# Weighted values in halves, and a dense expert stage on split fp16 products

### Which function is being tuned?

```python
# third: 16-head attention over 154 keys
probs = softmax(einsum('bhqd,bhkd->bhqk', q, k) / sqrt(8))
x = x + (einsum('bhqk,bhkd->bhqd', probs, v) ... ) @ Wo.T + bo

# fourth: 8 experts of width 512, two chosen per token
...                                            # distances to centroids -> top 2 -> comb (tokens x experts)
h = gelu(einsum('bnd,edf->bnef', x, W1) + b1)
y = einsum('bnef,efd->bned', h, W2) + b2
out = einsum('bne,bned->bnd', comb, y)
x = x + out
```

### What was edited?

Second attention: for groups 0 to 3 the products with the "rest" keys and those with the "main" keys become separate calls, placed between single score pairs; the first attention still runs both together. Two of ScalarE's copies move accordingly.

Dense experts: each fp32 output product becomes three fp16 products (high x high, high x low, low x high). ScalarE makes the weights' high part (8 extra activations of 128x512, times 256), VectorE the low part. For each hidden chunk the Gelu is also written as fp16: by a second Gelu from PSUM on ScalarE for 20 chunks, by a copy on VectorE for 12; the low part is a subtraction on VectorE (28 chunks) or GpSimd (4). The hidden products use four banks of PSUM in place of two, the output products start later in the order (`LATE`, `+ 3`), and each output tile signals by itself.

```diff
-LATE = 3
+CHUNKS = EXPERTS * CH
+HIGH_ON_VECTOR = [n for n in range(2 * CH, CHUNKS) if n % 2]
+LOW_ON_POOL = [n for n in range(3 * CH, CHUNKS - CH) if n % CH == CH - 1]
+LATE = 6
...
         def hidden_bank(n):
-            return bank(0 if n % 2 else 5)
+            return bank(n % 4)
+
+        def y_bank(e, t):
+            return bank((7, 4, 5, 0)[t] if e == EXPERTS - 1 else 6 + e % 2)
...
             def gelus(steps):
                 for n in steps:
-                    e, c = divmod(n, CH)
+                    e, at = n // CH, n % (2 * CH)
                     wait(act, h_mm, 0, n + 1)
                     if e >= 2:
-                        wait(act, y_mm, 0, e - 1)
-                    nc.scalar.activation(dense_hidden[:, e % 2, c], hidden_bank(n), ACT.Gelu, bias=eb1[:, n:n + 1],
+                        wait_lows(act, n - 2 * CH)
+                    nc.scalar.activation(dense_hidden[:, at], hidden_bank(n), ACT.Gelu, bias=eb1[:, n:n + 1],
                                          scale=1.0 / W1_SCALE).then_inc(gelu.sem, 1)
+                    if n in HIGH_ON_SCALAR:
+                        if e >= 2:
+                            wait(act, y_mm, 0, TILES * (e - 1))
+                        nc.scalar.activation(dense_hi[:, at], hidden_bank(n), ACT.Gelu, bias=eb1[:, n:n + 1],
+                                             scale=1.0 / W1_SCALE).then_inc(high_act.sem, 1)
+
+            def output_weights(experts):
...
+                    nc.scalar.activation(ew2_hi(e), ew2[:, e], ACT.Copy, scale=W2_SCALE).then_inc(s_ew2_hi, 1)
...
             attention_transposed(DENSE)
             slots_at(BATCH, "attention")
+            output_weights([4, 5])
             slots_at(BATCH, "norm3")
+            output_weights([6, 7])
             normalised_transposed(DENSE)
...
+            def low_output_weights(experts):
+                for e in experts:
+                    dve.wait_ge(s_ew2_hi, e + 1)
+                    nc.vector.scalar_tensor_tensor(out=ew2_lo[:, e], in0=ew2[:, e], scalar=W2_SCALE, in1=ew2_hi(e),
+                                                   op0=ALU.mult, op1=ALU.subtract).then_inc(s_ew2_lo, 1)
+
+            def dense_halves(e):
+                for n in range(CH * e, CH * (e + 1)):
+                    at = n % (2 * CH)
+                    wait(dve, gelu, 0, n + 1)
+                    if n % CH == 0 and e >= 2:
+                        wait(dve, y_mm, 0, TILES * (e - 1))
+                    if n in HIGH_ON_VECTOR:
+                        nc.vector.tensor_copy(dense_hi[:, at], dense_hidden[:, at]).then_inc(high_dve.sem, 1)
+                    if n in LOW_ON_VECTOR:
...
+                        nc.vector.tensor_tensor(dense_lo[:, at], dense_hidden[:, at], dense_hi[:, at],
+                                                ALU.subtract).then_inc(low_dve.sem, 1)
...
             slot_adds(1)
             normalise(DENSE, 1)
+            low_output_weights(range(4))
             third_residual(DENSE)
+            low_output_weights(range(4, EXPERTS))
             low_half()
...
-            expert_adds(range(4))
-            slot_adds(DENSE - 1)
-            expert_adds(range(4, EXPERTS))
+            dense_halves(1)
+            for e in range(2, EXPERTS):
+                dense_halves(e)
+                expert_adds(range(e - 2, e - 1))
+                if e == EXPERTS - 3:
+                    slot_adds(DENSE - 1)
+            expert_adds(range(EXPERTS - 2, EXPERTS))
...
             def hidden_step(n):
-                elif n >= 2:
-                    wait(pe, gelu, 0, n - 1)
+                elif n == 2:
+                    wait(pe, z_out, DENSE, 1)
+                elif n >= 4:
+                    wait(pe, gelu, 0, n - 3)
+                    wait(pe, high_act, 0, up_to_chunk(n - 4, HIGH_ON_SCALAR))
...
             def output_step(n):
                 e, t = divmod(n, TILES)
                 if t == 0:
-                    wait(pe, gelu, 0, CH * (e + 1))
-                    if e >= 2:
+                    wait_lows(pe, CH * e + CH - 1)
+                    if e == 0:
+                        wait(pe, slot_out, DENSE - 1, LOADS)
+                        pe.wait_ge(s_ew2_lo, EXPERTS)
+                    elif e >= 2:
                         wait(pe, y_used, 0, TILES * (e - 1))
...
                 for c in range(CH):
-                    mm = nc.tensor.matmul(bank(6 + e % 2)[:, t * D:(t + 1) * D],
-                                          dense_hidden[:, e % 2, c, t * P:(t + 1) * P], ew2[:, e, c],
-                                          start=(c == 0), stop=(c == CH - 1))
-                if t == TILES - 1:
-                    mm.then_inc(y_mm.sem, 1)
+                    g_high, g_low = (g[:, e % 2 * CH + c, t * P:(t + 1) * P] for g in (dense_hi, dense_lo))
+                    nc.tensor.matmul(dst, g_high, ew2_hi(e)[:, c], start=(c == 0), stop=False)
+                    nc.tensor.matmul(dst, g_high, ew2_lo[:, e, c], start=False, stop=False)
+                    mm = nc.tensor.matmul(dst, g_low, ew2_hi(e)[:, c], start=False, stop=(c == CH - 1))
+                mm.then_inc(y_mm.sem, 1)
...
                 if second:
-                    for k in range(2, 5):
-                        score_pair(b, 1, k)
-                    weighted_values(b, 1, 0)
+                    score_pair(b, 1, 2)
+                    weighted_rest(b, 1, 0)
+                    score_pair(b, 1, 3)
+                    weighted_rest(b, 1, 1)
+                    score_pair(b, 1, 4)
+                    weighted_main(b, 1, 0)
                     score_pair(b, 1, 5)
                     score_pair(b, 1, 6)
+                    weighted_main(b, 1, 1)
...
                 if second:
-                    weighted_values(b, 1, 1)
+                    score_pair(b, 1, 7)
+                    weighted_rest(b, 1, 2)
+                    score_pair(b, 1, 8)
...
-                    for k in range(7, PAIRS):
-                        score_pair(b, 1, k)
-                    weighted_values(b, 1, 2)
-                    weighted_values(b, 1, 3)
+                    weighted_rest(b, 1, 3)
+                    score_pair(b, 1, 9)
+                    weighted_main(b, 1, 2)
+                    weighted_main(b, 1, 3)
...
-            late = CH * LATE
-            expert_steps(range(CH), range(0))
-            expert_steps(range(CH, late), range(late - CH))
+            expert_steps(range(LATE), range(0))
             weight_transposes(DENSE)
+            expert_steps(range(LATE, 2 * CH), range(1))
             bias_products(DENSE)
-            expert_steps(range(late, CH * EXPERTS), range(late - CH, CH * (EXPERTS - 1)))
-            expert_steps(range(0), range(CH * (EXPERTS - 1), CH * EXPERTS))
+            expert_steps(range(2 * CH, CHUNKS), range(1, TILES * EXPERTS))
```

More of the change, by code:

```diff
@@ L52 @@
 W1_SCALE = 256.0
+W2_SCALE = 256.0
 CONV_SCALE = 256.0
@@ L141, in copies_first, with up_to_chunk @@
     return work
-LATE = 3
+CHUNKS = EXPERTS * CH
+HIGH_ON_VECTOR = [n for n in range(2 * CH, CHUNKS) if n % 2]
+LOW_ON_POOL = [n for n in range(3 * CH, CHUNKS - CH) if n % CH == CH - 1]
+LATE = 6
 BIT_STEPS = 26
+def up_to_chunk(n, chunks):
+    return sum(k <= n for k in chunks)
+HIGH_ON_SCALAR = [n for n in range(CHUNKS) if n not in HIGH_ON_VECTOR]
+LOW_ON_VECTOR = [n for n in range(CHUNKS) if n not in LOW_ON_POOL]
 SECOND_VALUES = 5 + 2 * PER_GROUP
@@ L291, in build @@
         comb = sb("comb", [P, TILES, EXPERTS])
+        comb_y = sb("comb_y", [P, TILES, EXPERTS])
         chosen = sb("chosen", [P, TILES, CHOICES, EXPERTS], F16)
@@ L319, in build, with ew2_hi @@
         y_rows = hidden[:, :, :, P:P + D]
-        dense_hidden = probs[:, 0:2 * CH].rearrange("p (r c) t -> p r c t", r=2)
+        dense_hidden = probs[:, 0:2 * CH]
+        dense_hi, dense_lo = (probs[:, at:at + CH].rearrange("p n t -> p (n t)").bitcast(F16).rearrange(
+            "p (n t) -> p n t", n=2 * CH) for at in (2 * CH, 3 * CH))
+        def ew2_hi(e):
+            home = (v_main[0], v_rest[0], v_main[1], v_rest[1])[e // 2]
+            both = home[:].rearrange("p h f -> p (h f)").bitcast(F16)
+            return both[:, e % 2 * HIDDEN:(e % 2 + 1) * HIDDEN].rearrange("p (c d) -> p c d", c=CH)
+        ew2_lo = o_t[:].rearrange("p g t -> p (g t)").bitcast(F16).rearrange("p (e c d) -> p e c d", e=EXPERTS, c=CH)
         ps = ctx.enter_context(nc.psum_tensor("ps", [P, 8 * 512], F32))
@@ L407, in build @@
         s_ew1_lo = sem("s_expert_w1_low")
+        s_ew2_hi = sem("s_expert_w2_high")
+        s_ew2_lo = sem("s_expert_w2_low")
         x_loaded = [sig(f"x_loaded{b}", 16) for b in range(BATCH)]
@@ L477, in build @@
         gelu = sig("gelu", EXPERTS * CH)
-        y_mm = sig("expert_output", EXPERTS)
+        comb_scaled = sig("comb_scaled", 1)
+        high_act = sig("gelu_high_on_scalar", EXPERTS * CH)
+        high_dve = sig("gelu_high_on_vector", EXPERTS * CH)
+        low_dve = sig("gelu_low_on_vector", EXPERTS * CH)
```

(108 more changed lines are left out.)

### What did one profiled run look like?

One profiled execution on the slowest core, in us unless ns is written; L12 is line 12 of the kernel. 1 busy time (PEld: TensorE's weight loads), 2 busy tenths in 40 slices (PEclk: granted clock), 3 DMA queues, 4 the chain that ended last, 5 costly groups with the idle time before them and its releaser, 6 DMA issues.

```text
span 522.5 us, 10149 instructions
## 1 busy us (share of the span) xinstructions
PE 472.8 (90%) x3642; PEld 272.7 (52%) x3642; DVE 322.1 (62%) x1068; ACT 271.8 (52%) x472; POOL 103.7 (20%) x143
## 2 busy tenths in 40 slices
PE   5999989998898998899999998899589789998997
PEld 1424443432445342344447883359468158876886
DVE  7889598798388889779776343275865024701132
ACT  2476337616725755644773456645334764454342
POOL 5700200040210040171004100540050500014000
PEclk9999999997999999999997998999969899999899
DMA  6791100000100000012000113010110410011000
GB/s 194 213 307 51 38 0 3 1 20 2 37 1 1 1 21 0 2 38 79 1 2 26 37 43 92 15 27 21 41 37 27 122 32 21 23 46 31 2 21 20
DMA packets 31976, 22.17 MB, mean 42 GB/s; under 512 B 5672, under 2 KB 28472, under 8 KB 31928
## 3 DMA queue, kind: packets, MB, share of 16 engines
q1 hardware_dynamic: 29528, 17.90, 12.1%
q0 software_dynamic: 1536, 3.15, 2.1%
q10 hardware_dynamic: 864, 0.47, 0.3%
HBM read 13.98 MB, written 7.54 MB: 41 GB/s over the span
## 4 chain that ended last, share of the span: by engine, by line
PE 63%; DVE 21%; ACT 11%; issue 3%; POOL 1%; DMA 1%; ACTq 0%; DVEq 0%; POOLq 0%
PE ps L1923 10%; PE ps L1860 8%; DVE q_feat L1490 8%; PE ps L1767 6%; ACT probs L885 4%; PE ps L1907 3%; PE ps L1699 3%; PE ps L1904 2%; PE ps L1950 2%; PE ps L1847 2%; PE ps L1848 2%; PE ps L1933 2%; ACT L831 2%; PE ps L1850 2%; PE ps L1849 2%
## 5 line engine op out<-in xcount | busy, mean ns | idle before, releaser
L1490 DVE TENSOR_REDUCE q_feat<-ps 128x6 f16<-128x924 f32 (+1 forms) x96 | 93.6, 1015 | 40.3 <-PE ps L1950 29.5
L885 ACT ACTIVATE probs<-ps 128x1024 f32<-128x1024 f32 x80 | 77.8, 1026 | 18.5 <-PE ps L1907 11.9
L1699 PE MATMUL ps<-ones,ident 128*128 128x512 f16 x171 | 48.0, 393 | 5.8 <-DVE minus_round L1112 4.5
L1860 PE MATMUL ps<-ew,hidden 128*128 x360 | 51.2, 287 | 0.3 <-ACT hidden L809 0.3
L1860 PEld LDWEIGHTS ps<-ew,hidden 128*128 128x128 f32 x360 | 44.4, 195 | 2.3 <-issue 1.5
L1847 PE MATMUL ps<-tile_hot,eb_rows 128*128 128x128 f16 x180 | 40.9, 227 | 4.0 <-ACT slot_t L800 4.0
L1848 PE MATMUL ps<-slot_t,ew_hi 128*128 128x128 f16 x180 | 41.1, 228 | 0.1
L1849 PE MATMUL ps<-slot_t,ew_hi 128*128 128x128 f16 x180 | 40.8, 227 | 0.0
L1850 PE MATMUL ps<-slot_t,ew_lo 128*128 128x128 f16 x180 | 40.7, 226 | 0.0
L800 ACT ACTIVATE slot_t<-ps 128x256 f16<-128x256 f16 x45 | 17.2, 383 | 45.0 <-PE ps L1834 44.9
L679 POOL DMA_INDIRECT y_back<-slots_out,places x24 | 24.5, 1023 | 70.9 <-DMA slots_out<-hidden 64.4
(11 more groups left out here) (317 smaller groups left out, 875.6 us busy)
## 6 DMA issues: line engine op xcount, KB each, us to landing
slot_rows<-slots_in SPq DMA_DIRECT2D x9, 256.0 KB, 3.4
slots_out<-hidden SPq DMA_DIRECT2D x9, 256.0 KB, 2.3
hidden<-moe_w_dram SPq DMA_DIRECT2D x1, 2048.0 KB, 9.0
slots_in<-slot_rows SPq DMA_DIRECT2D x2, 960.0 KB, 7.0
out_dram<-y_sum SPq DMA_DIRECT2D x4, 256.0 KB, 2.2
x_in<-x_dram SPq DMA_DIRECT2D x3, 256.0 KB, 2.8
slot_rows<-slots_in SPq DMA_DIRECT2D x3, 192.0 KB, 4.0
slots_out<-hidden SPq DMA_DIRECT2D x3, 192.0 KB, 2.3
```

Of the source, the lines that this page charges most:

```text
L885: nc.scalar.activation(probs[:, slot:slot + 2, :], bank(2 * (k % 2), 2).rearrange("p (c t) -> p c t", c=2), ACT.Exp).then_inc(exped[l].sem, 1)
L1490: nc.vector.tensor_reduce(shift[:, :, h0:h0 + n], scores.rearrange("p s (h k) -> p s h k", k=KEYS), AX_X, ALU.max, negate=True).then_inc(m ...
L1699: nc.tensor.matmul(bank(i), ident16[:], ones16[:].unsqueeze(1).broadcast_to([P, TILES, P]), start=True, stop=True)
L1860: mm = nc.tensor.matmul(slot_out_bank(m, k)[:, at:at + D], slot_hidden[:, k % 2, c], ew2_flat[:, c * D:][:, bass.ds(first_of[m, k], D)], s ...
```

### How long did it take before?

| what | value |
|---|---|
| median of 3 runs | 524.62 us (521.27 to 525.34) |
| profiled execution: its time, its span | 524.27 us, 522.5 us |
| PE / PEld busy | 472.8 us (90%) / 272.7 us (52%) |
| DVE, ACT, POOL busy | 322.1, 271.8, 103.7 us |
| mean granted TensorE clock | 0.967 |
| `L1923` weighted values, share of the chain that ended last | 10% |
| `L1767` dense output products, share of that chain | 6% |
| first and last start of the output products `L1767` | 467.0 and 518.4 us |

### What was predicted before the run?

TensorE, busy 90% of the span, was taken to bound both changed places. The sum was 524.6 - 7 (attention) - 7 (dense products) + 1 - 1, about 511, with perhaps 1 us for stalls: 512 us, range 504 to 518.5.

### Faster or slower?

Faster: a run takes 2.4% less time than it did.

The kernel takes 511.19 us (median; 509.96 to 512.69) against 524.62 us before: ratio 0.9759, 95% interval 0.9722 to 0.9797. The profiled execution took 510.84 us, its span 509.1 us.

A forecast was written before the change was run, and what follows sets the result against it.

The forecast's parts named there:

- 7 us by putting a group of weighted values in halves between the scores: Second attention: halved groups of weighted values between score pairs shorten ScalarE's waits, 7 us together over four batches.
- ScalarE starved behind a whole group: Second attention, final batch: ScalarE waits behind a whole group, 2.11 us before the first copy, 1.12 us before the last.
- 3 us in the last batch, 1.5 us in each of the others: Second attention: 3 us in the last batch, without overlap; about half in each earlier period, where VectorE partly sets pace.
- 0.22 us on each of 32 output tiles, 7 us: Dense stage: twelve fp16 products take 0.67 us where four fp32 products took 0.89 us; 7 us saved over 32 tiles.
- TensorE never pauses once the stage runs: Dense stage: TensorE bounds it and never pauses once it runs; TensorE is busy 90% of the whole span.
- old bubble: Dense stage: the bubble around the bias products, expected to be worth about what the new opening costs; no size given.
- the opening: Dense stage's start: first eight chunks go at ScalarE's pace; cost about equals the bubble around the bias products.
- 1 us for stalls: Allowance of perhaps 1 us for stalls, added to the sum of about 511 us.
- the splits kept pace: Dense stage: after eight chunks, nearly TensorE's pace, about 1.3 us per chunk and output tile, with little slack.
- Two weight activations on the chain, 1 us: Ahead of the last normalised transpose, on the chain: two weight activations lose about 1 us.
- the last addition, 1 us back: Dense stage's end: the last tile needs one addition, not four, giving 1 us back.

### Why the time was right and two of its reasons were not

The forecast was 512 us (504 to 518.5), the time is 511.19 us. The main cause of the gain is not cheaper arithmetic. It is that TensorE no longer waits and then runs at half clock, at two kinds of place: between the scores of the second attention, and around the bias products of the dense stage. Dummy products in the attention's waits alone brought 5.4 us of the 7.1 us of the attention part. Moving only the bias products shortened the dense stage by 2.9 us, and the whole new order of that stage with the old fp32 products gave the same time as the full change (510.78 and 511.19 us). The other way round, the cheaper products in the old order, was not run.

- **Attention: 7 us by putting a group of weighted values in halves between the scores.** The sum held: with the attention part alone the kernel takes 517.41 us, 7.1 us less. The reason given, that ScalarE starved behind a whole group, names only the smaller part. Before, TensorE was busy 0.47, 0.39 and 0.39 of three microseconds between scores in the last batch; the granted clock then stood at 0.50 (1.2 GHz), and the group of values took 3.21 us where a later one takes 1.90 us. Three dummy products ahead of each of three scores, with the order of the real work unchanged, held the clock at 1.00 and gave 519.14 us. The Trainium skill, "TensorE: Matmul & The Clock Gate", Part 1, says that "activity releases the throttle"; the run with the dummies agrees. What the order adds is 519.14 - 517.41 = 1.7 us.
- **Attention: 3 us in the last batch, 1.5 us in each of the others.** This step missed. The traces show 1.8 us in the last batch and 4.2, 0 and 1.5 us in the others. Batch 0 gained most: its clock of 0.86 became 1.00, and the dummies alone gave 2.5 of its 4.2 us. Batch 1 ran at full clock in both kernels and took 22.53 and 22.54 us. Batch 2 still ran at 0.90 after the change; two later traces with the same order in the attention (fp32 products in the dense stage, or no chunk splits) have 1.00 there and 1.6 us less. That the four shares still add up to about 7 us is luck.
- **Dense: 0.22 us on each of 32 output tiles, 7 us.** The size was right: without the chunk splits, the fp16 products make the stage 7.1 us shorter than fp32 products in the same order (46.9 against 54.0 us). The Trainium skill, same page, section "Wait — 56ns, not 53.3ns?", has 55.6 ns between the starts of 128-column products at full clock; twelve took 0.67 us here, 0.056 us each, which agrees.
- **Dense: TensorE never pauses once the stage runs.** This reason failed. In the kernel before it waited 0.68 us ahead of the bias products and 1.34 us for the additions behind them, and then ran at a granted clock of 0.50: from 479 to 487 us it was busy 5.98 of 8 us, at a mean clock of 0.79. The prediction named an old bubble at this place, but only set it off against what the opening would cost. With nothing but the bias products moved, the stage took 56.5 instead of 59.4 us; with the whole new order and fp32 products it took 54.0 us, 5.4 us less.
- **Dense: the opening costs about what the old bubble did, and 1 us for stalls.** The first half nearly held: the opening, where ScalarE takes each chunk twice, costs about 2 us, and the bubble was worth 2.9 us. The rest was mis-sized. The stalls took about 2 us at the end, not 1: the last experts' subtractions of 0.69 us and additions queue on VectorE, and TensorE waits 2.2 us for them. And the new order gave 5.4 us in all, 0.8 us of it by the shorter end named below. The chunk splits cost 4.4 us (51.3 us with them, 46.9 us without); the two come near each other, so the sum was right by luck.
- **In between, the splits kept pace.** From 466 us on, a hidden chunk and an output tile take 1.32 us together, and TensorE was busy 16.00 of the 16.00 us from 474 to 490 us. That they would run nearly at TensorE's pace was right. ScalarE had more slack than reckoned: 1.4 us for a chunk's two Gelus is twice the 0.69 us of one record, but such records overlap. In the opening they start 0.57 us apart (458.69, 459.27, 459.84), so a chunk takes 1.15 us.
- **Two weight activations on the chain, 1 us; the last addition, 1 us back.** Both held: TensorE's wait for the last normalised transpose grew from 1.3 to 2.3 us, and the end after the last product shrank from 3.75 to about 3.0 us.

So the fp16 products, with their splits, give the stage 54.0 - 51.3 = 2.7 us and cost at least 1.0 us ahead of it; in the whole kernel's time nothing of that can be told from zero. The intervals against the kernel before (0.9722 to 0.9797 with them, 0.9675 to 0.9840 without) leave a difference of a few microseconds either way open. A part may lie elsewhere: the stretch of the last batch from the loading of the Gelu table to that of the Exp table took 58.39 us in the full change and 60.97 us with fp32 products, at mean granted clocks of 0.88 and 0.83, while batch 2's second attention was 1.6 us shorter with fp32 products, at 1.00 against 0.90. Why the clock fell longer in one than in the other was not tested.

### What carries over to other kernels?

When a change makes products cheaper and also moves them, time the new order with the old products: here the order and the cheaper products were worth 5.4 and 7.1 us in the stage, and making the cheaper products' operands took 4.4 us back. Look at the granted clock behind every run of short waits on TensorE; where it has fallen, work that is ready anyway, put into these waits, can shorten what follows as well as the waits. Read more than one trace for it, since the same order here ran at 0.90 in one and at 1.00 in another. And look for the place where a late side product (here a bias) starts a chain of additions that frees the output banks: issuing it a few tiles earlier is one number in the program, and shortened the stage by 2.9 us here.

### What was not expected of the hardware?

Putting useless work into TensorE's waits made the kernel faster: nine dummy products in each second attention took the kernel from 524.49 to 519.14 us. The level was 0.50 of the granted clock behind waits of only 0.5 to 0.85 us each, between which TensorE did work; no long pause was needed. But such a stretch does not always do it: in batch 1 of the kernel before TensorE was busy 0.49, 0.39 and 0.46 of three microseconds at the same place (205 to 208 us), and the clock stayed at 1.00. What decides between the two is not shown.
